# Feed-forward rows of six graphs turned by VectorE and DMA, not TensorE

### What is the reference?

```python
# layer 0: 12 heads
x = layernorm(x + attention0(x, adj))
# layer 1: 8 heads, then feed-forward with 1536 hidden columns
h = rmsnorm(x + attention1(x, adj), alpha1, gamma1)
ff = silu(h @ w1 + b1) @ w2 + b2
x = layernorm(x + rmsnorm(h + ff, alpha2, gamma2))
```

### What does the change do?

Graphs 8 and 9 (half 0) and 12 to 15 (half 1) are no longer turned on TensorE. VectorE turns each 32x32 block of a graph's rows in place of the block (`turn_blocks`). Four DMAs a graph write the blocks to DRAM at their turned places, in pieces of 32 numbers or 128 bytes (`store_blocks`); one or three DMAs a graph read the turned rows back, in pieces of 512 bytes (`load_turned`). Graphs 10 and 11 stay on TensorE: 6 transposes remain of 24. The halves of half 0 are made in two parts, one for the loaded columns and one for those in PSUM, the low ones chunk by chunk. On VectorE the turns stand at the ends of steps 9 and 10, and among the gates of half 0 (after the 4th, 5th, 6th and 9th). SyncE issues the last four graphs' stores and loads behind `w24` and `w25` and ahead of the first result's store. The load of `w13` moves from step 10 to step 14, as its staging area holds the loaded graphs 8 and 9.

```diff
+EARLY_TURNED = 2
+TURNED = [n for n in range(N, STEPS) if n % G < EARLY_TURNED or n // G == PHASES - 1]
...
+    x_again = nc.dram_tensor("x_again", [STEPS, D, P], F32, kind="Internal").ap()
...
+        early_x = stage[:, 2, :, early]
+        late_x = [scores[:, 0:4, :].rearrange("p h k -> p (h k)"), scores[:, 4:8, :].rearrange("p h k -> p (h k)"),
+                  probs[:, 0, 0:4, :].rearrange("p h k -> p (h k)")]
...
+            def store_blocks(n):
+                sp.wait_ge(blocks_made, BLOCK_NO[n] + 1)
+                places = x_again[n].rearrange("(e b) (i a) -> i b e a", b=32, a=32)
+                for i in range(P // 32):
+                    sp.dma_start(places[i], blocks_at(n)[32 * i:32 * (i + 1), :].rearrange("b (e a) -> b e a", a=32)).then_inc(blocks_stored[n % G], 16)
+
+            def load_turned(n):
+                ph, cols = n // G, slice((n % G) * P, (n % G + 1) * P)
+                sp.wait_ge(blocks_stored[n % G], 64 * stores_of(n))
+                src = x_again[n].rearrange("(c p) k -> p c k", p=P)
+                if n < N + G:
+                    sp.dma_start(early_x[:, :, cols], src).then_inc(early_loaded[ph], 16)
+                else:
+                    for c in range(DC):
+                        sp.dma_start(late_x[c][:, cols], src[:, c, :]).then_inc(early_loaded[ph], 16)
...
             load_w("w24")
             load_w("w25")
+            for n in range(N + G, STEPS):
+                store_blocks(n)
+            for n in range(N + G, STEPS):
+                load_turned(n)
...
-                for g in range(G):
-                    mm = pe.transpose(turn_bank[t][c][:, g * P:(g + 1) * P], x_nat[:, t * G + g, c * P:(c + 1) * P], ident[:, :])
+                for g in range(EARLY_TURNED, G):
+                    mm = pe.transpose(turn_bank[c][:, g * P:(g + 1) * P], x_nat[:, g, c * P:(c + 1) * P], ident[:, :])
                 mm.then_inc(turned, 1)
...
-            for c in range(DC):
-                turn_h(1, c)
             second(0, 3)
...
+            def high_early():
+                act.wait_ge(early_loaded[GROUPS], 16 * EARLY_TURNED)
+                act.wait_ge(j_ready, USE_NO[("V", PHASES - 1, G - 1)] + 1)
+                act.activation(xT[:, HIGH, :, early], early_x, ACT.Copy).then_inc(early_high, 1)
...
+            def high_second_h(c):
+                act.wait_ge(early_loaded[PHASES - 1], 16 * DC * G)
+                act.wait_ge(xT_free, 1)
+                act.activation(xT[:, HIGH, c, :], late_x[c], ACT.Copy).then_inc(hT_high, 1)
...
+            def turn_blocks(n):
+                dve.wait_ge(fin_ready, n + 1)
+                if n == N:
+                    dve.wait_ge(pv_ready, N)
+                if n >= N + G:
+                    dve.wait_ge(pv_ready, STEPS)
+                dve.transpose(blocks_at(n), x_nat[:, n % N, :]).then_inc(blocks_made, 1)
...
+            def low_first_h(c):
+                dve.wait_ge(early_high, 1)
+                dve.tensor_tensor(xT[:, LOW, c, early], early_x[:, c, :], xT[:, HIGH, c, early].bitcast(F32), ALU.subtract)
+                dve.wait_ge(hT_high, c + 1)
+                dve.tensor_tensor(xT[:, LOW, c, late], turn_bank[c][:, late], xT[:, HIGH, c, late].bitcast(F32),
+                                  ALU.subtract).then_inc(hT_low, 1)
...
+                if n - 1 in TURNED and n - 1 < N + G:
+                    turn_blocks(n - 1)
...
             for k, m in enumerate(GATE[0]):
                 split_gate(0, m)
                 if k == 1:
                     residual(STEPS - 1)
                     moments(STEPS - 1)
+                if k in (3, 4, 5, 8):
+                    turn_blocks(N + G + (3, 4, 5, 8).index(k))
```

More of the change, by code:

```diff
@@ L77 @@
 HELD = 5
+EARLY_TURNED = 2
+TURNED = [n for n in range(N, STEPS) if n % G < EARLY_TURNED or n // G == PHASES - 1]
+BLOCK_NO = {n: i for i, n in enumerate(TURNED)}
 EXPS_FIRST = [4 if n < 2 else 8 for n in range(STEPS)]
@@ L93, in out_parts, with stores_of @@
     return [slice(0, D)] if n < N - 1 else [slice(0, D // 2), slice(D // 2, D)]
+def stores_of(n):
+    return sum(m <= n and m % G == n % G for m in TURNED)
 def at_least(eng, sem, value):
@@ L208, in build, with blocks_at @@
         w2_extra = sb("w2_extra", [P, 2, 2, D], F32R)
+        early = slice(0, EARLY_TURNED * P)
+        late = slice(EARLY_TURNED * P, TOK)
+        early_x = stage[:, 2, :, early]
+        late_x = [scores[:, 0:4, :].rearrange("p h k -> p (h k)"), scores[:, 4:8, :].rearrange("p h k -> p (h k)"),
+                  probs[:, 0, 0:4, :].rearrange("p h k -> p (h k)")]
+        def blocks_at(n):
+            if n < N + G:
+                heads = (pT, scores)[n % 2][:, 8:11, :]
+            else:
+                heads = (pT[:, 0:3, :], pT[:, 3:6, :], probs[:, 1, 0:3, :], probs[:, 1, 3:6, :])[n % G]
+            return heads.rearrange("p h k -> p (h k)")
         held = [adj[:, 0:G, :].rearrange("p g k -> p (g k)")] + [
@@ L225, in build @@
         o_bank = bank[:, 7, :]
-        turn_bank = [[j_bank[:, c, :] for c in range(DC)], [o_bank, s_bank[:, 3, :], j_bank[:, 0, :]]]
+        turn_bank = [j_bank[:, c, :] for c in range(DC)]
         f_banks = [j_bank[:, i, :] for i in range(JB)] + [s_bank[:, 3, :]]
@@ L270, in build @@
         x1_stored = sem("x1_stored")
+        blocks_made = sem("blocks_made")
+        blocks_stored = [sem(f"blocks_stored{g}") for g in range(G)]
+        early_loaded = [sem(f"early_loaded{ph}") for ph in range(PHASES)]
+        early_high = sem("early_high")
         turned = sem("turned")
@@ L352, in build @@
         LOAD_AT = {1: ["K1"], 2: ["Q1"], 3: ["V1"], 4: ["O1"], 6: ["w10"], 7: ["w11"], 9: ["w12"],
-                   10: ["w13"], 11: ["w20"], 12: ["w23"], 14: ["w21"], 15: ["w22"]}
+                   11: ["w20"], 12: ["w23"], 14: ["w21", "w13"], 15: ["w22"]}
         SPLIT_AT = {2: ["K1"], 3: ["Q1"], 4: ["V1"], 5: ["O1"], 7: ["w10"], 9: ["w11"], 10: ["w12"],
@@ L403, in store_x1, with move_x @@
                 sp.dma_start(x1[n], x_nat[:, n, :]).then_inc(x1_stored, 16)
+            def store_blocks(n):
[7 more added lines that the diff above has]
+                src = x_again[n].rearrange("(c p) k -> p c k", p=P)
+                if n < N + G:
+                    sp.dma_start(early_x[:, :, cols], src).then_inc(early_loaded[ph], 16)
+                else:
+                    for c in range(DC):
+                        sp.dma_start(late_x[c][:, cols], src[:, c, :]).then_inc(early_loaded[ph], 16)
+            def move_x(n):
+                store_blocks(n)
+                sp.wait_ge(w_low, W_NO["V0"])
+                load_turned(n)
             for c in range(DC):
@@ L434, in _ @@
                     load_vector("b2_b", b2, 2)
+                if n - 2 in TURNED and n - 2 < N + G:
+                    move_x(n - 2)
                 for name in LOAD_AT.get(n, []):
+                    if name == "w13":
+                        sp.wait_ge(hT_low, DC)
                     load_w(name)
@@ L578, in output, with turn_h @@
                 mm.then_inc(op_ready, 1)
-            def turn_h(t, c):
-                pe.wait_ge(fin_ready, N + G * (t + 1))
+            def turn_h(c):
+                pe.wait_ge(fin_ready, N + G)
                 wait_emptied(pe, *all_of("V", PHASES - 1))
-                if t == 1:
-                    pe.wait_ge(y_ready, STEPS)
-                for g in range(G):
-                    mm = pe.transpose(turn_bank[t][c][:, g * P:(g + 1) * P], x_nat[:, t * G + g, c * P:(c + 1) * P], ident[:, :])
+                for g in range(EARLY_TURNED, G):
+                    mm = pe.transpose(turn_bank[c][:, g * P:(g + 1) * P], x_nat[:, g, c * P:(c + 1) * P], ident[:, :])
                 mm.then_inc(turned, 1)
@@ L652, in _ @@
                     for c in range(DC):
-                        turn_h(0, c)
+                        turn_h(c)
                 for m in HELD_EARLY.get(n, []):
@@ L744, in high_o, with high_first_h @@
                                ACT.Copy).then_inc(o_high_done, 1)
[L746 to L751, removed]
+            def high_early():
+                act.wait_ge(early_loaded[GROUPS], 16 * EARLY_TURNED)
+                act.wait_ge(j_ready, USE_NO[("V", PHASES - 1, G - 1)] + 1)
+                act.activation(xT[:, HIGH, :, early], early_x, ACT.Copy).then_inc(early_high, 1)
+            def high_first_h(c):
+                act.wait_ge(turned, c + 1)
+                act.activation(xT[:, HIGH, c, late], turn_bank[c][:, late], ACT.Copy).then_inc(hT_high, 1)
+            def high_second_h(c):
+                act.wait_ge(early_loaded[PHASES - 1], 16 * DC * G)
+                act.wait_ge(xT_free, 1)
+                act.activation(xT[:, HIGH, c, :], late_x[c], ACT.Copy).then_inc(hT_high, 1)
             def hold(m):
                 act.wait_ge(f_ready, m + 1)
+                if m in (1, 2):
+                    act.wait_ge(blocks_stored[m - 1], 64)
                 act.activation(held[m], f_banks[F_AT[m]], ACT.Copy).then_inc(f_read, 1)
```

(20 more changed lines are left out.)

### What did one profiled run look like?

How to read it: one execution, slowest core, us unless ns; L and a number is a source line. 1 busy time by engine, 2 the same in 40 slices (tenths; PEclk the granted TensorE clock), 3 DMA queues, 4 the chain that set the end, 5 groups by cost and what they waited for, 6 DMA issues and landing times.

```text
span 272.5 us, 6095 instructions; the slowest of 8 cores (270.9 to 272.5 us)
## 1 busy us (share of the span) xinstructions
PE 259.5 (95%) x2080; PEld 228.7 (84%) x2080; DVE 180.6 (66%) x608; ACT 158.7 (58%) x480; POOL 151.8 (56%) x182
## 2 busy tenths in 40 slices
PE   1999999999999999999999999999999999999990
PEld 1789887899888799888899888788999988899980
DVE  2448977999997967737685664588564664326664
ACT  3447977998899678484855985698100267530000
POOL 1005655687767785678779779549931436003331
PEclk9999999999999999999999999999999999999996
DMA  6989654004513320600013003505011012000011
GB/s 126 245 222 267 118 143 149 2 1 120 147 8 111 125 49 32 188 17 4 2 34 116 29 1 89 124 23 169 5 58 60 11 47 61 0 0 2 30 49 37
DMA packets 17102, 20.58 MB, mean 76 GB/s; under 512 B 3376, under 2 KB 16304, under 8 KB 17072
## 3 DMA queue, kind: packets, MB, share of 16 engines
q1 hardware_dynamic: 17072, 20.20, 26.9%
HBM read 17.05 MB, written 3.15 MB: 74 GB/s over the span
## 4 chain that ended last, share of the span: by engine, by line
PE 95%; DMA 1%; DVE 1%; issue 1%; POOL 0%; ACT 0%; POOLq 0%; SPq 0%; DVEq 0%
PE bank L630 18%; PE bank L610 18%; PE bank L480 14%; PE bank L477 10%; PE bank L576 9%; PE bank L546 6%; PE bank L507 6%; PE bank L522 4%; PE bank L560 4%; DMA stage<-in_L_gnn_Wk_dram 1%; PE bank L566 1%; PE bank L533 1%; PE bank L493 1%; PE bank L587 1%; POOL z_scalars L1198 0%
## 5 line engine op out<-in xcount | busy, mean ns | idle before, releaser
L724 ACT ACTIVATE probs<-scores,neg_max 128x128 f32<-128x128 f32 x160 | 62.2, 395 | 11.8 <-DVE neg_max L917 10.2
L610 PE MATMUL bank<-xT,w_slot 128*128 128x512 f32 x216 | 51.2, 393 | 0.0
L1152 POOL TENSOR_TENSOR probs<-probs,weight 128x512 f32<-128x512 f32 x40 | 40.6, 1041 | 17.5 <-DVE weight L938 15.0
L610 PEld LDWEIGHTS bank<-xT,w_slot 128*128 128x128 f32 x216 | 40.1, 188 | 8.6 <-issue 0.4
L917 DVE CUSTOM_DVE_ANT_0 scores<-bank,adj 128x128 f32<-128x128 f32 x160 | 35.0, 286 | 0.4 <-PE bank L522 0.3
L724 ACT ACTIVATION_READ_ACCUMULATOR probs<-scores,neg_max 128x1 f32 x160 | 30.8, 193 | 0.0
L736 ACT ACTIVATE pT<-bank 128x512 f32<-128x512 f32 x40 | 21.1, 590 | 11.7 <-PE bank L546 11.7
L480 PE MATMUL bank<-xT,w_slot 128*128 128x512 f32 x108 | 27.0, 397 | 0.0
L975 DVE TENSOR_TENSOR gT<-bank,gT 128x512 fp32r<-128x512 f32 x24 | 16.2, 689 | 16.1 <-ACT gT L775 15.9
L1198 POOL TENSOR_TENSOR z_scalars<-z_scalars,minus_half 128x1 f32<-128x1 f32 x8 | 6.4, 798 | 33.5 <-DVE z_scalars L990 33.5
L480 PEld LDWEIGHTS bank<-xT,w_slot 128*128 128x128 f32 x108 | 19.7, 188 | 4.0
(11 more groups left out here) (128 smaller groups left out, 520.2 us busy)
## 6 DMA issues: line engine op xcount, KB each, us to landing
stage<-in_L_gnn_w_dram SPq DMA_DIRECT2D x8, 576.0 KB, 4.5
x_nat<-in_x_dram SPq DMA_DIRECT2D x2, 768.0 KB, 15.2
x<-x_nat SPq DMA_DIRECT2D x8, 192.0 KB, 3.5
v<-x SPq DMA_DIRECT2D x8, 192.0 KB, 2.7
out_dram<-xb SPq DMA_DIRECT2D x7, 192.0 KB, 1.9
probs<-in_x_turned_dram SPq DMA_DIRECT2D x3, 256.0 KB, 6.6
pT<-in_x_turned_dram SPq DMA_DIRECT2D x1, 768.0 KB, 13.0
stage<-in_L_gnn_Wk_dram SPq DMA_DIRECT2D x3, 192.0 KB, 6.8
```

The costliest lines, as they stand in the source:

```text
L610: mm = pe.matmul(f_banks[F_AT[k]], w[:, a, c, (m % PIECE) * P:(m % PIECE + 1) * P], xT[:, b, c, :], start=i == 0, stop=i == len(todo) - 1)
L724: op = act.activation(probs[:, n % 2, h, :], scores[:, h, :], ACT.Exp, scale=-1.0, bias=neg_max[:, n % 2, h:h + 1], accum_out=row_sum[:, n ...
L1152: pool.tensor_tensor(probs[:, n % 2, hs, :], probs[:, n % 2, hs, :], weight[:, n % 2, hs].unsqueeze(2).to_broadcast([P, HB, P]), ALU.mult) ...
```

### How long did it take before?

| what | before |
|---|---|
| time, median of 3 runs | 275.14 us (274.51 to 275.5) |
| profiled execution, its own time | 274.4 us |
| its span, slowest core (all: 270.9 to 272.5) | 272.5 us |
| granted clock of TensorE, by core | 0.990 to 0.996 |
| PE busy | 259.5 us, 95% |
| VectorE (DVE) busy | 180.6 us, 66% |
| ScalarE (ACT) busy | 158.7 us, 58% |
| GpSimd (POOL) busy | 151.8 us, 56% |
| chain that ended last: PE | 95%, of it the transposes of `turn_h` (L587) 1% |
| VectorE busy, 172 to 190 us (hidden chunks of half 0) | 13.26 of 18 us |
| DMA packets, whole span | 17102, of them 3376 under 512 B |

### What was predicted before the run?

The prediction took TensorE to bound the kernel where the change acts (PE 95% of the chain that ended last). It summed 275.1 - 1.9 (transposes removed) + 0.3 (waiting added) = 273.5 us, range 272.7 to 275.6.

### Faster or slower?

Run time stayed within half a per cent, down by 0.32%.

| | before | with the change |
|---|---|---|
| time, median of 20 runs each | 274.92 us | 274.02 us |
| ratio, 95% interval | | 0.9968 (0.9955 to 0.9981) |
| the same two kernels measured again later (13 and 8 runs) | 275.17 us | 273.89 us, 0.9958 (0.994 to 0.9976) |
| profiled execution, its span on the slowest core | 274.4, 272.5 us | 273.74, 272.0 us |
| TensorE (PE) busy | 259.5 us | 257.8 us |

What follows compares the result with a forecast made beforehand.

Steps and rivals of the forecast that it cites:

- What is removed: Transposes on TensorE: all of half 1's, 1.2 us, and six of half 0's, 0.65, about 1.9 us, all on the path.
- VectorE's turns in steps 9 and 10 hide: Two of VectorE's six turns, estimated at 0.5 us each, should hide in steps 9 and 10.
- what the change adds on the path: Four turns among the gates add 2 us to VectorE; expected waiting 0 to 0.6 us, likeliest 0.3.
- the fifth gate chunk of `second(0, 0)`: second(0, 0) wants the held fifth gate at about 190.8 us; VectorE's low half of later gates moves past 190.5.
- The DMAs of half 1 come in time: Half 1's stores end at 203 us, loads at 208; their area comes free at 209, PE leaves it some 5 later.
- the 45 ns: Estimated engine time per small packet in half 1's DMAs; 6144 packets over 16 engines last 17 us.
- The way to the slower side that the prediction named: Small packets cost 69 ns or more, loads end near 217 us, half 1 waits over 3 us: 276.8; slower 0.17.

Runs made afterwards that it cites:

- that with one: The changed kernel, but in step 13 GpSimd's addition waits until the first low chunk of half 0 is made: 279.41 us against 280.62 before, ratio 0.9959.

### Why was the prediction right, and where a step of it failed?

The prediction was 273.5 us, 1.6 us under the kernel before, and its range of 272.7 to 275.6 us held the time. The direction was right; the gain was about 1 us (274.02 against 274.92 us, 0.9968; on another chip 273.89 against 275.17 us, 0.9958). What is removed was priced from the right rows. What is added was not: the range had room for a loss three times the expected one, and that it held the time is luck as far as that term goes.

- **What is removed.** It said that TensorE never stands idle at either turn, so that 18 of 24 transposes are worth about 1.9 us, all on the path. Right: the transposes of half 0 (the first four graphs) shrank from 1.29 to 0.63 us of TensorE's time and the 1.23 us of half 1's went, 1.89 us. The 36 matmuls that stood behind half 1's ran another 0.1 us faster without them, so the removal was worth about 2.0 us.
- **VectorE's turns in steps 9 and 10 hide.** Right: from step 1 to the transposes in step 13 all cores need 110.64 to 110.71 us, with the change and without.
- **The step that failed: what the change adds on the path, put at 0.3 us.** It measured 1.0 to 1.1 us, in two waits of TensorE, and the prediction named neither. It looked for one at the fifth gate chunk of `second(0, 0)`, the feed-forward's second product of the first graph. That one never came: the nine matmuls there took 1.56 to 1.59 us with the change and 1.56 before. One real wait stands in step 13, where the high and low halves of half 0 are now made in two parts; the prediction put no price on them, and they cost 0.58 us. The other is for the low half of w24, the weights of the last three hidden chunks, in `second(0, 0)`: 0.49 us, and 0.57 by the time half 1 begins.
- **The main cause** of the lost half: VectorE's subtractions with both inputs in SBUF are held up while a GpSimd instruction that reads SBUF is running. In step 13 the change moved one input of the low half from PSUM to SBUF, beside a GpSimd addition of 1.0 us, and the first subtraction took 1.25 us; with that addition begun later it took 0.42 us and TensorE's wait was gone on all eight cores. For w24 VectorE's four turns (on some cores a late load of w24, whose cause no run shows) made VectorE 0.4 us later, just behind the start of GpSimd's four additions instead of just ahead of it, and its low half ended 1.0 us later; with those additions held back until it was made, turns and stores in place, the wait fell from 0.49 us to 0.1 or less. On all 48 cores of the six traces in which that subtraction began beside a GpSimd addition, it ended 1.21 to 1.22 us after the addition's end. With both GpSimd pieces moved, the stretch from step 13 to half 1 was 1.86 us shorter than before and the kernel took 272.86 us, 0.9908 (0.9872 to 0.9944) of the kernel before. The Trainium skill, "SBUF — State Buffer", sections "SBUF: two separate sides" and "Who interferes with whom", states this rule: VectorE and GpSimd share a pair of ports, an instruction of VectorE with two SBUF inputs contends with one of GpSimd that reads SBUF, and whichever starts first has it for the whole instruction. The traces agree: 1.25 us against 0.42, and the same VectorE work with one input in PSUM, beside the same addition, was not held up.
- **The DMAs of half 1 come in time.** Right, with a size off. It put the end of the stores at 203 us and of the loads at 208, with 45 ns for a packet of 128 bytes. On the slowest core of the changed kernel the last store was issued by 198.6 us and its last packet ended at 199.6; the last of the loads, issued by 204.4 us, landed at 205.8. ScalarE began with the rows at 210.5 us, when TensorE freed the area. The term that was too large is the 45 ns: in that trace the 6144 packets of 128 bytes took 13.4 ns of an engine each (all 9216 packets from 184 to 208 us, weight loads among them, took 58.3% of 16 engines, 24 ns each). The last small packet ended 1.0 us behind the last store's issue, so it was SyncE's row of issues that set the end of the stores:

```profile
186.03 7.88 SPq L439 DMA_DIRECT2D x_again<-pT  x8
193.96 4.66 SPq L439 DMA_DIRECT2D x_again<-probs  x8
...
203.93 0.43 SPq L450 DMA_DIRECT2D probs<-x_again  x1
204.40 0.43 SPq L516 DMA_DIRECT2D out_dram<-xb  x1
```

Sixteen stores take it 12.6 us, twelve loads 5.7 us, while the small packets at 13.4 ns fill 16 engines for an estimated 5 us. The way to the slower side that the prediction named, packets of 69 ns and more, is answered by the same 13.4 ns.

### What carries over to other kernels?

When work leaves the engine that bounds a kernel, list for each instruction that is moved or gets a new source where its inputs lie, and what GpSimd does at that moment: VectorE reading twice from SBUF, beside GpSimd, has a cost that its usual duration doesn't show. A VectorE instruction that is longer than its like and ends a fixed time behind a GpSimd instruction (here 0.28 us for the small subtraction, 1.21 us for the large one) is the sign of it. And a late start can be harmless in one place and cost a whole foreign instruction 0.2 us later, so look for what the delayed engine meets next, not only for the total of the added work.

### What did the runs show of the hardware beyond that?

- The hold-up goes both ways. GpSimd's four additions of 128x384 span 5.01 to 5.07 us where VectorE's subtraction falls among them. Where it is done before they begin, they span 4.25 us on the chip with the clock of 0.99 and 3.9 us on the other; why these two differ is open. The addition that comes second takes 2.1 to 2.2 us and ends 0.86 to 0.88 us after VectorE's end, on all 48 cores.
- VectorE waits for one of GpSimd's instructions, not for a whole row that stand close to one another: begun 0.2 us behind the first of the four additions, the subtraction took 2.05 us, 0.7 more than the 1.35 it took with none beside it, and the four last over 4 us.
- Chips granted different clocks to the same kernel: it took 274.9 and 275.2 us where the mean clock was 0.99, and 280.6 us on one chip with 0.96. On that one, in the four kernels traced there, the full clock stood in step 13, the mean from 186 to 212 us was 0.86 to 0.91, with stretches at 0.81, and waits of 0.5 us of TensorE vanished under its own longer matmuls. Whether denser work also lowers the clock granted there stays open: the kernel with both GpSimd delays took 279.56 us, that with one 279.41 us.
